# Class rows of the first units straight from SBUF, their first loads in three pieces, and three groups of rows on VectorE

### What does this kernel compute?

```python
h = jnp.maximum(_layernorm(x, axis=-1), 0.0)          # x: 5000 x 128
a = adj * (y @ y.T)                                   # y: one-hot classes, 5000 x 16
a = a / jnp.maximum(jnp.sum(jnp.abs(a), axis=1, keepdims=True), 1e-12)
x = x + 0.9 * (a @ h) + 0.1 * h0
h = jnp.maximum(_layernorm(x, axis=-1), 0.0)
Wh = h @ W
e = leaky_relu(Wh @ a1 + (Wh @ a2).T, 0.2)
att = softmax(where(adj > 0, e, -9e15), axis=-1)      # adj without the classes
x = x + relu(att @ Wh)
```

### Which lines change?

The class rows of slots 0 to 3, and those of `pick` for the first two groups, are copied from the codes' tile in SBUF to their row by one DMA each (a row's 5000 bytes, 40 bytes from each of 125 partitions), 12 on SyncE's queue and 3 on ScalarE's; slot 4 and the five buffers used once still load theirs from `class_code`. The first four units load their columns as three pieces (0 to 1004, 1004 to 2004, the rest) and not two. Of the groups of rows that ScalarE normalised in the loop, 6 and 7 and also group 3 are done by VectorE.

```diff
--- before.py
+++ after.py
@@ -73,7 +73,9 @@
 MIX = 0.9
 PAIRS = NT // 2
 BATCH = (0, 3 * T, 6 * T, NT)
-ACT_ROWS = (1, 2, 3, 5, 6, 7, 9)
+ACT_ROWS = (1, 2, 5, 9)
+ROWS_STEP = {2: 4, 5: 6, 7: 7, 9: 8}
+FIRST_CUT = 2 * GR + 4
 Z_SLOTS = 3
 EARLY = NT - T
 EARLY_PAIRS = 2
@@ -240,7 +242,7 @@
         const_set, ident_set, pick_set = sem("const_set"), sem("ident_set"), sem("pick_set")
         code_step, code_out = sem("code_step"), sem("code_out")
         pick_in = [sem(f"pick_in{i}") for i in range(2)]
-        codes_in = sem("codes_in")
+        codes_in, first_codes, pick_first = sem("codes_in"), sem("first_codes"), sem("pick_first")
         dve_step, pool_step = sem("dve_step"), sem("pool_step")
         wT_raw, wT_set, wa_raw, wx_set = sem("wT_raw"), sem("wT_set"), sem("wa_raw"), sem("wx_set")
         stats_set, var_set, std_set = sem("stats_set"), sem("var_set"), sem("std_set")
@@ -250,6 +252,7 @@
         adj_in = [[sem(f"adj_in{i}_{j}") for j in range(2)] for i in range(SLOTS)]
         once_in = [[sem(f"once_in{i}_{j}") for j in range(2)] for i in range(ONCE)]
         once_codes = sem("once_codes")
+        first_in = [sem(f"first_in{i}") for i in range(FIRST)]
         x_pad, ones_set, pads_set = sem("x_pad"), sem("ones_set"), sem("pads_set")
         none_left, diag_set = sem("none_left"), sem("diag_set")
         blk_v = sem("blk_v")
@@ -298,6 +301,13 @@
                 return once_in[u - SLOTS], 32
             return adj_in[u % SLOTS], 32 * (u // SLOTS + (1 if u < SLOTS else 0))
 
+        def code_row(v):
+            return v.bitcast(U8).rearrange("p (n c) -> p n c", c=YB)
+
+        def code_of(n, m):
+
+            return code8[0:n, m * YB:(m + 1) * YB].bitcast(U8)
+
         def of_turn(q):
             return (q + HALF) % GROUPS
 
@@ -334,9 +344,16 @@
                     sp.wait_ge(x_pad, 1)
                 load_tiles(xs[:, g * T:(g + 1) * T, :], x, g, x_in[g])
 
+            sp.wait_ge(code_step, 10)
+            for u in range(FIRST):
+                for m in range(CODE):
+                    sp.dma_start(code_row(abuf[RB + m:RB + m + 1, u, 0:N]), code_of(RB, m)).then_inc(first_codes, 16)
+
             for s in range(STEPS):
                 g, l = s // PER, s % PER
                 if l == 0 and 2 <= g + 1 < GROUPS:
+                    if g == 1:
+                        sp.wait_ge(code_out, 32)
                     sp.wait_ge(blk_v, s)
                     sp.dma_start(pick[RB:P, (g + 1) % 2].bitcast(U8),
                                  codes[:, (g + 1) * GR:(g + 2) * GR]).then_inc(pick_in[(g + 1) % 2], 16)
@@ -407,7 +424,7 @@
 
                 if u >= SLOTS + ONCE and piece == 0:
                     pool.wait_ge(blk_v, LAST[last_in_slot(u)] + 1)
-                c0, c1 = ((0, CUT), (CUT, N))[piece]
+                c0, c1 = ((FIRST_CUT if u < FIRST else 0, CUT), (CUT, N))[piece]
                 for lo, hi in ((0, WIDE), (WIDE, RB)):
                     pool.dma_start(block_of(u)[lo:hi, c0:c1], adj[u * RB + lo:u * RB + hi, c0:c1]
                                    ).then_inc(landed(u)[0][piece], 16)
@@ -420,6 +437,10 @@
                                         ).then_inc(summed_a, 1)
 
             pool.wait_ge(x_in[GROUPS - 3], 16)
+            for u in range(FIRST):
+                for lo, hi in ((0, WIDE), (WIDE, RB)):
+                    pool.dma_start(abuf[lo:hi, u, 0:FIRST_CUT], adj[u * RB + lo:u * RB + hi, 0:FIRST_CUT]
+                                   ).then_inc(first_in[u], 16)
             for piece in range(2):
                 for u in range(FIRST):
                     load(u, piece)
@@ -479,15 +500,24 @@
                 u, o = SEQ[s]
                 g, t = u // T, u % T
                 if s == 0:
-                    pe.wait_ge(codes_in, 16)
+                    pe.wait_ge(first_codes, 16 * CODE * FIRST)
                     pe.wait_ge(pads_set, 2)
                     pe.wait_ge(pick_set, 1)
                 if o == 0:
-                    pe.wait_ge(landed(u)[0][0], landed(u)[1])
+                    if u < FIRST:
+                        pe.wait_ge(first_in[u], 32)
+                    else:
+                        pe.wait_ge(landed(u)[0][0], landed(u)[1])
                     if u == SLOTS:
                         pe.wait_ge(once_codes, 16)
-                    if t == 0:
-                        pe.wait_ge(pick_in[g % 2], 16 * (g // 2 + 1))
+                    if u == FIRST:
+                        pe.wait_ge(codes_in, 16)
+                    if t == 0 and g < 2:
+                        pe.wait_ge(pick_first, 16 * CODE)
+                    elif t == 0:
+                        pe.wait_ge(pick_in[g % 2], 16 * (g // 2))
+                if o == 1 and u < FIRST:
+                    pe.wait_ge(landed(u)[0][0], landed(u)[1])
                 if o == 2:
                     pe.wait_ge(landed(u)[0][1], landed(u)[1])
                 set_free(("octet", s))
@@ -616,14 +646,15 @@
                 act.dma_start(bass.AP(tensor=codes.tensor, offset=codes.offset + lo * YB,
                                       ap=[[YB, hi - lo], [N, CODE], [1, YB]]),
                               code8[lo:hi].bitcast(U8).rearrange("p (m n) -> p m n", m=CODE)).then_inc(code_out, 16)
+            act.wait_ge(pick_set, 1)
+            for m in range(CODE):
+                act.dma_start(code_row(pick[RB + m:RB + m + 1].rearrange("p s c -> p (s c)")),
+                              code_of(2 * GR // YB, m)).then_inc(pick_first, 16)
             act.wait_ge(const_set, 2)
             deviation_0(0)
             act.wait_ge(code_out, 32)
-            act.wait_ge(pick_set, 1)
-            for g in range(2):
-                act.dma_start(pick[RB:P, g].bitcast(U8), codes[:, g * GR:(g + 1) * GR]).then_inc(pick_in[g], 16)
-            act.dma_start(abuf[RB:P, :, 0:N].bitcast(U8),
-                          bass.AP(tensor=codes.tensor, offset=codes.offset, ap=[[N, CODE], [0, SLOTS], [1, N]])
+            act.dma_start(abuf[RB:P, FIRST:SLOTS, 0:N].bitcast(U8),
+                          bass.AP(tensor=codes.tensor, offset=codes.offset, ap=[[N, CODE], [0, SLOTS - FIRST], [1, N]])
                           ).then_inc(codes_in, 16)
             act.dma_start(xbuf[RB:P, :, 0:N].bitcast(U8),
                           bass.AP(tensor=codes.tensor, offset=codes.offset, ap=[[N, CODE], [0, ONCE], [1, N]])
@@ -1049,6 +1080,7 @@
             low_h(0)
             low_h(1)
             newton(1)
+            rows_0(3)
             low_h(2)
             for s in range(STEPS):
                 octet(s)
@@ -1059,8 +1091,8 @@
                     newton(2)
                 if s % 2 == 0 and 2 <= s < 2 * GROUPS - 4:
                     low_h(2 + s // 2)
-                if s in (2, 9):
-                    rows_0(4 if s == 2 else 8)
+                if s in ROWS_STEP:
+                    rows_0(ROWS_STEP[s])
                 p, l = s // PER - 1, s % PER
                 if p >= 0 and l in PARTS:
                     PARTS[l](p)
```

### What did one profiled run look like?

One profiled execution on the slowest core, in us unless ns is written; L12 is line 12 of the kernel. 1 busy time (PEld: TensorE's weight loads), 2 busy tenths in 40 slices (PEclk: granted clock), 3 DMA queues, 4 the chain that ended last, 5 costly groups with the idle time before them and its releaser, 6 DMA issues.

```text
span 730.2 us, 17238 instructions
## 1 busy us (share of the span) xinstructions
PE 651.9 (89%) x6527; PEld 571.4 (78%) x6527; DVE 602.8 (83%) x1312; ACT 573.4 (79%) x789; POOL 133.9 (18%) x194
## 2 busy tenths in 40 slices
PE   0689999999999999934779999999999999999994
PEld 0479999999988899923557888888888888888883
DVE  6767676677586676775999999999999999999993
ACT  3797877877877777735887988888888888989793
POOL 3916015344453432002210000000000000000000
PEclk9999999999999999965999999999999999999998
DMA  8999999999999999210004040303060000000000
GB/s 188 109 108 143 194 125 182 162 144 181 169 142 156 168 109 98 41 57 15 1 0 156 1 155 11 143 9 146 7 205 14 0 14 0 14 0 14 0 14 15
DMA packets 36811, 62.28 MB, mean 85 GB/s; under 512 B 9919, under 2 KB 30321, under 8 KB 35476
## 3 DMA queue, kind: packets, MB, share of 16 engines
q0 software_dynamic: 12800, 25.01, 34.2%
q1 hardware_dynamic: 22918, 36.00, 14.4%
q10 hardware_dynamic: 1038, 0.56, 0.3%
HBM read 121.15 MB, written 15.40 MB: 187 GB/s over the span
## 4 chain that ended last, share of the span: by engine, by line
PE 71%; DMA 11%; DVE 8%; issue 5%; ACT 4%; POOL 1%; ACTq 0%; DVEq 0%
PE ps L576 43%; PE ps L514 17%; PE ps L498 9%; DMA arena<-in_adj_dram 8%; DVE arena L1081 4%; ACT mask L692 1%; DMA arena<-class_code 1%; PE ps L530 1%; ACT arena L770 1%; ACT arena L644 1%; DMA class_code<-mask 1%; PE ps L523 1%; DVE arena L1094 1%; POOL arena L412 1%; DMA mask<-in_L_gnn_y_dram 1%
## 5 line engine op out<-in xcount | busy, mean ns | idle before, releaser
L576 PE MATMUL ps<-arena 128*128 128x258 f16 x3200 | 363.1, 274 | 26.2 <-DVE arena L1094 10.1
L576 PEld LDWEIGHTS ps<-arena 128*128 128x128 bf16 x3200 | 311.5, 98 | 77.8 <-issue 13.4
L1081 DVE SCALAR_TENSOR_TENSOR arena<-arena,mask 128x500 bf16<-128x500 f32 x400 | 282.3, 747 | 0.0
L692 ACT ACTIVATE mask<-ps 128x1000 fp8e5<-128x1000 f32 x200 | 199.0, 1008 | 46.3 <-PE ps L498 44.6
L760 ACT ACTIVATE arena<-arena 128x1000 bf16<-128x1000 bf16 x200 | 198.6, 1037 | 35.2 <-PE ps L576 18.2
L514 PE MATMUL ps<-arena 128*128 128x257 f16 x1600 | 209.7, 273 | 0.8 <-DVE arena L1032 0.4
L1032 DVE TENSOR_SCALAR arena<-mask 128x1000 fp8e5<-128x1000 uint8 x200 | 138.9, 695 | 79.4 <-ACT mask L692 76.4
L514 PEld LDWEIGHTS ps<-arena 128*128 128x128 fp8e5 x1600 | 147.5, 97 | 19.4 <-DVE arena L1032 1.5
L498 PE MATMUL ps<-arena 128*128 128x125 fp8e5 x1400 | 107.3, 220 | 12.9 <-DMA arena<-class_code 6.5
L412 POOL DMA_DIRECT2D arena<-in_adj_dram x140 | 95.3, 688 | 114.6 <-PE ps L498 104.3
L498 PEld LDWEIGHTS ps<-arena 128*128 128x128 fp8e5 x1400 | 91.9, 99 | 20.7 <-DMA arena<-in_adj_dram 7.4
(11 more groups left out here) (132 smaller groups left out, 309.8 us busy)
## 6 DMA issues: line engine op xcount, KB each, us to landing
mask_spill<-mask SPq DMA_DIRECT2D x20, 625.0 KB, 10.6
mask<-mask_spill SPq DMA_DIRECT2D x5, 2500.0 KB, 9.4
arena<-in_adj_dram POOLq DMA_DIRECT2D x35, 327.7 KB, 25.0
arena<-in_adj_dram POOLq DMA_DIRECT2D x35, 219.2 KB, 22.4
arena<-f_row SPq DMA_DIRECT2D x10, 250.0 KB, 6.4
xs<-in_x_dram SPq DMA_DIRECT2D x9, 256.0 KB, 5.9
arena<-in_L_gnn_h_dram SPq DMA_DIRECT2D x9, 256.0 KB
out_dram<-xs SPq DMA_DIRECT2D x10, 224.0 KB
```

Of the source, the lines that this page charges most:

```text
L576: last = nc.tensor.matmul(acc_b[:, t, m, :], src[:, p % 4, j * GW + t * RB:j * GW + t * RB + P], xm[:, k, m].rearrange("p h c -> p (h c)") ...
L692: nc.scalar.activation(mask[:, g % HALF, o * KS:(o + 1) * KS, t * RB:(t + 1) * RB].rearrange("p (b k) c -> p b k c", b=2), banks_of(("octe ...
L1081: last = nc.vector.scalar_tensor_tensor(vbuf[:, p % 4, j * GW:(j + 1) * GW], f1b[:, dsn(q % HALF * GW, GW)], nf2[:, k:k + 1], m, ALU.is_gt ...
```

### How fast was the old version?

| what | value |
|---|---|
| time, median of 3 runs (lowest to highest) | 732.36 us (731.63 to 733.43) |
| profiled execution: time / span in the profile | 732.02 us / 730.2 us |
| TensorE matmul, busy | 651.9 us (89%) |
| VectorE, busy | 602.8 us (83%) |
| ScalarE, busy | 573.4 us (79%) |
| GpSimd, busy | 133.9 us (18%) |
| adjacency loads (software queue) | 12800 packets, 25.01 MB written |

### Did it help?

Run time went up by 5.8%.

The changed kernel takes 775.78 us (median of 4 runs, 771.74 to 776.27) against 732.78 us for the kernel before on the same chip: 1.0576 times as long, 95% interval 1.0538 to 1.0615. The profiled execution has a span of 774.1 us, 43.9 us more than before.

The account below looks back on a forecast made before the run. It took the start and then ScalarE to bound the kernel up to 50 us, and adjacency transfers up to about 240 us. Of some 5 us gained early about 1 us would remain: 731.2 us, range 725.5 to 735.0.

Parts of the forecast that it names:

- the first fill at about 17 us: Start of the kernel: without the round trip through DRAM, TensorE's first fill comes at about 17 us; class rows landed at 21.8.
- The way to slower: Start: 1,575 pieces of 40 bytes push every adjacency load back by 3 us, ending at 735.5 us; chance of slower 0.18.
- The fill that stood at 51.7 us, 5 us earlier: Early layer 1: with some 4.6 us of ScalarE's work moved to VectorE, this fill comes some 5 us earlier.
- ScalarE set the pace: From the first fill up to 50 us: ScalarE binds, with 23.99 of 28 us busy.
- the adjacency is the limit to about 240 us: Layer 1: DMA engines are full and TensorE catches up with the adjacency loads, at 198.7 and 241.8 us.
- The other half of the claim: Layer 1: TensorE, 5 us earlier, waits for the adjacency; about 1 us in all remains, nearly everything past 241.8 us unchanged.

### Why was the prediction wrong?

**The cause.** The kernel became 43 us slower because the class rows, copied directly in 1,500 pieces of 40 bytes, landed at 71.0 us instead of 21.8, and TensorE can't start without them. The copies run on few DMA engines, five by their completions, and on each of these a piece goes through for about every adjacency packet (from 40 to 55 us 49 packets of rows on each of the five, against 51.5 adjacency packets on each of sixteen). With the rows sent through DRAM again, and nothing else undone, the kernel took 733.1 us, 1.001 times the time before. With the adjacency loads held back the same pieces had landed at 24.9 us. With each copy cut in two, so that it spreads over sixteen and thirteen engines, they landed at 43.6 us and the kernel took 747.9 us.

**The step that failed: the first fill at about 17 us.** I took away the two transfers that ended last, the store of the codes to DRAM and the load back, 5.13 and 7.98 us, and counted some 5 us of their 13 as gained. The 8 us left for what comes in their place rest on no row, and 1,500 pieces beside the adjacency loads are not priced in them. The first fill came at 71.06 us. The load that the copies replaced moved the rows in packets of 5,000 bytes, three for each slot; the new one needs a turn for each 40 bytes, at the time when the adjacency has filled the queues. The store ahead of that load has such pieces too, but 375 of them, and issued before the adjacency loads started: 375 direct pieces issued early were no limit either (732.9 us), and the same 375 issued when the engines were full took until 53.9 us. Nor would quick rows have given 17 us. With only the first slot's rows copied, early, they had landed at 18.3 us, and the first fill still waited until 22.3 us for the first unit's first piece of columns. I had counted on that piece landing sooner, cut to half its columns; by the completions in the traces it landed at 22.1 us there and at 21.6 us in the changed kernel, against 18.2 us in the kernel before.

**The term that was named and mis-sized.** The way to slower that I gave was these pieces, at 3 us and 735.5 us. I let them push back the adjacency loads. The loads were not pushed back at all (1.60 MB from 25 to 40 us, against 1.59); the pieces themselves were, by about 46 us. Here, where two queues shared engines by turns, the small transfer paid and not the large one.

**The fill that stood at 51.7 us, 5 us earlier.** This failed too, and apart from the rows: I had ScalarE set the pace from the first fill on. With the rows through DRAM and the other two parts kept, the first fill stood at 21.82 us, now held by the adjacency, and the third came 2.5 us sooner (24.14 us against 26.66). But VectorE, busy with statistics and rows, took up the fourth mask hardly sooner, and by then the lead was gone; first the kernel before, then this one, from their timelines (start us, us, engine, line, operation, tiles):

```profile
32.16 0.68 DVE L1032 TENSOR_SCALAR arena<-mask 128x1000 fp8e5<-128x1000 uint8 x1
```

```profile
31.98 0.68 DVE L1051 TENSOR_SCALAR arena<-mask 128x1000 fp8e5<-128x1000 uint8 x1
```

From 34 to 50 us ScalarE was relieved as meant (11.76 us busy, 16.00 before), but there the twelfth fill waited for an adjacency load that landed at 44.7 us, and stood at 44.76 us against 44.04. In the kernel before that load had landed at 43.4 us, only 0.6 us ahead of the fill. So the fill in question came at 53.2 us, and the first load into a freed slot went out at 54.1 us against 52.6.

**The claim that held: the adjacency is the limit to about 240 us.** Without the direct copies the two other parts brought nothing, with adjacency loads of 31 us on the chain at the same two places. With the adjacency loads held back by 13.1 us the span was 12.0 us longer, though the first fill was only 7.9 us late. And where the start was very late, about 5 us of it came back, and no load was on the chain of layer 1 any more. The other half of the claim, that the adjacency takes back what the start gains, was not put to the test to the end: no run had gained anything like 5 us by the time the first slot came free.

**Open.** That a completion counts an engine is a reading that the cut into 112 and 13 rows bears out; the trace has no number of the engine that a packet ran on. That cut also doubles the issues, so the two effects are not apart in it. Why the first unit's first piece of columns landed later with the change, though it was half as wide, was not tried; in a run that cut the row copies in two it landed at 17.0 us. How much of the 5 us that come back is due to the loads, and how much to the work moved to VectorE, was not tried either.

### What carries over to other kernels?

Before a round trip through DRAM is replaced by a direct copy, count the pieces that the direct copy makes, the engines it runs on, and ask what else is in the queues at that time: 1,500 pieces cost 4 us after the last issue with the bulk load held back and 46 us beside it. If a small transfer gates the start, issue it before the bulk, in few long runs, or hold the bulk for the few microseconds, and price that too (13.1 us of hold cost 12.0 us here). And when a wait is taken away, look in the trace for the next one at the same place: here the first fill's next wait, for the adjacency, ended within 1 us of the old one.

### What did the hardware show that I had not expected?

- On an engine with both kinds of work, packets of 40 bytes and packets of some 2 KB took turns about one for one: 49 against 51.5 per engine in 15 us with five engines, 46.5 against 48.8 with sixteen; over the longer stretch from 30 to 70 us, with five, it was 107 against 130. The Trainium skill, page "DMA: Bandwidth & Descriptors", section "Queues, rings and completion order", has each DMA engine go round the queues that have work, a packet at a time, and a packet is typically some 9 to 17 descriptors. The counts agree with the going round. With the size of a turn the trace does not agree: from 30 to 70 us never more than nine pieces start within 0.25 us on all engines together, mostly two to five, so a turn passed far fewer here.
- Each completion took a packet of its own: 60 with the whole copies, 348 with the cut ones. A share of one piece per engine thus came to two packets.
- SyncE was itself held back: eight of its twelve issues took 0.7 to 0.9 us, one took 1.5 us, two took 3.3 us, and the last 15.0 us; with the loads held back the longest took 1.91 us.
